# Destination nodes moved from a dense adjacency matrix to gathered groups, 26 nodes and four chunks of edges each

## The edit

Gathered groups: 45 groups of 26 nodes with four chunks instead of 85 groups of 12 nodes with two. 1170 nodes are gathered instead of 1020, in 180 chunks per layer instead of 170; 1955 nodes are left to the dense matrix, in 391 groups of five instead of 421. The last column block has 155 columns instead of 305. The ring still has eight chunks. `fatS` and `msgs` move to a part of SBUF that later stages use again.

```diff
@@ -40,22 +40,23 @@
     XG = [(0, 4), (4, 10), (10, 16), (16, 22), (22, TILES)]
 
 
-    PER, FAT = 5, 12
-    FATS = 85
-    BUNCH = 17
+    PER, FAT, CH = 5, 26, 4
+    FATS = 45
+    BUNCH = 9
     BUNCHES = FATS // BUNCH
     THIN = N - FATS * FAT
     GROUPS = THIN // PER
-    SLOTS = GROUPS + 2 * FATS
+    SLOTS = GROUPS + CH * FATS
     QUAD = 4
     QN = QUAD * PER
     QUADS = -(-GROUPS // QUAD)
     WAVES = -(-SLOTS // P)
+    W128 = WAVES * P
     MC = TILES * PER
     MR = 8
     FULL = E // P
     LCOLS = -(-FULL // P)
-    assert THIN % PER == 0 and FATS % BUNCH == 0 and 2 * BUNCH * FAT <= 512 and QUAD * MC <= 512 and FULL > (LCOLS - 1) * P and E - FULL * P < P and E > 2 * P
+    assert THIN % PER == 0 and FATS % BUNCH == 0 and H * BUNCH * FAT <= 512 and MR % CH == 0 and QUAD * MC <= 512 and FULL > (LCOLS - 1) * P and E - FULL * P < P and E > (CH + 1) * P
     QB = [6, 14, 14, 14, 14, 14, 14]
     QB.append(QUADS - sum(QB))
     NB = len(QB)
@@ -118,9 +119,7 @@
         colsrc = sb("colsrc", [P, P])
         cols = sb("cols", [P, P])
         fill = sb("fill", [P, ROW])
-        fatS = sb("fatS", [P, 2 * FATS, FAT])
-        msgs = sb("msgs", [P, MR, D])
-        idx = sb("idx", [P, 2 * FATS], I32)
+        idx = sb("idx", [P, CH * FATS], I32)
         f_now = sb("f_now", [P, 2, 2])
         f_idx = sb("f_idx", [P, 2], I32)
         gw = sb("gw", [P, H, NE])
@@ -159,7 +158,9 @@
 
         with ExitStack() as gnn:
             X = gnn.enter_context(nc.sbuf_tensor("X", [P, H, NPAD], F32))
-            A = [gnn.enter_context(nc.sbuf_tensor(f"A{i}", [P, TILES * WMAX], F32)) for i in range(2)]
+            A = [gnn.enter_context(nc.sbuf_tensor(f"A{i}", [P, max(TILES * WMAX, 11 * W128)], F32)) for i in range(2)]
+            fatS = gnn.enter_context(nc.sbuf_tensor("fatS", [P, CH * FATS, FAT], F32))
+            msgs = gnn.enter_context(nc.sbuf_tensor("msgs", [P, MR, D], F32))
         with ExitStack() as end:
             end.enter_context(nc.sbuf_tensor("X_above", [P, H, NPAD], F32))
             xres = end.enter_context(nc.sbuf_tensor("xres", [P, H, NPAD], F32))
@@ -170,7 +171,6 @@
         inh, inl = (sb(name, [P, H, USED], F32R) for name in ("inh", "inl"))
 
 
-        W128 = WAVES * P
         slotT = work[:, 0:3 * W128].rearrange("p (k g) -> p k g", k=3)
         hotR = work[:, 2048:4096].rearrange("p (r e) -> p r e", e=P)
         valR = work[:, 4096:4096 + RING * QUAD * MC].rearrange("p (r e) -> p r e", e=MC)
@@ -188,7 +188,7 @@
         rel, hi_f, cmp_f = (edge[:, (4 + k) * W128:(5 + k) * W128].rearrange("p (v e) -> p v e", v=WAVES) for k in range(3))
         at_e = edge[:, 7 * W128:8 * W128].rearrange("p (v e) -> p v e", v=WAVES)
         prep = edge[:, 8 * W128:11 * W128].rearrange("p (k v e) -> p k v e", k=3, v=WAVES)
-        assert LCOLS == 4 and 11 * W128 <= TILES * WMAX
+        assert LCOLS == 4
 
 
         over = work[:, 4096:4096 + 8 * FC].rearrange("p (k c) -> p k c", k=8)
@@ -510,7 +510,7 @@
         @block.gpsimd
         def _(pool):
             nc.gpsimd.iota(bound_i[:, 0:GROUPS], [[PER, GROUPS]], base=0, channel_multiplier=0).then_inc(consts, 1)
-            nc.gpsimd.iota(bound_i[:, GROUPS:SLOTS], [[FAT, FATS], [0, 2]], base=THIN, channel_multiplier=0).then_inc(consts, 1)
+            nc.gpsimd.iota(bound_i[:, GROUPS:SLOTS], [[FAT, FATS], [0, CH]], base=THIN, channel_multiplier=0).then_inc(consts, 1)
             nc.gpsimd.iota(bound_i[:, SLOTS:W128], [[0, W128 - SLOTS]], base=N, channel_multiplier=0).then_inc(consts, 1)
             nc.gpsimd.iota(col_i[:, :], [[P, WAVES]], base=0, channel_multiplier=1).then_inc(consts, 1)
             nc.gpsimd.iota(iota_i[:, :], [[1, P]], base=0, channel_multiplier=0).then_inc(consts, 1)
@@ -562,10 +562,10 @@
             def fat_rows(l):
 
                 pool.wait_ge(hw_stored, 16 * len(XG) * (l + 1))
-                for c in range(2 * FATS):
+                for c in range(CH * FATS):
                     r = c % MR
-                    if c % 2 == 0 and (l or c >= MR):
-                        pool.wait_ge(fat_used, l * FATS + (c - MR) // 2 + 1)
+                    if c % CH == 0 and (l or c >= MR):
+                        pool.wait_ge(fat_used, l * FATS + (c - MR) // CH + 1)
                     nc.gpsimd.indirect_dma_start(
                         out=msgs[:, r, :], out_offset=None, in_=hw_dram,
                         in_offset=bass.IndirectOffsetOnAxis(ap=idx[:, c:c + 1], axis=0),
@@ -585,10 +585,11 @@
                     to = over[:, k, :] if k == WOV else over[:, k, :].bitcast(I32)
                     pool.dma_start(to[0:P - 1, :], of[0:cut].rearrange("(p c) -> p c", c=FC)).then_inc(over_in, 16)
                     pool.dma_start(to[P - 1:P, 0:E - cut], of[cut:E].rearrange("(a c) -> a c", a=1)).then_inc(over_in, 16)
-                for k, n in ((PREV, P), (PREV2, 2 * P)):
+                for k, n in ((PREV, P), (PREV2, CH * P)):
                     to = over[:, k, :].bitcast(I32)
-                    pool.dma_start(to[0:1, n:FC], dst[0:FC - n].rearrange("(a c) -> a c", a=1)).then_inc(over_in, 16)
-                    pool.dma_start(to[1:P - 1, :], dst[FC - n:cut - n].rearrange("(p c) -> p c", c=FC)).then_inc(over_in, 16)
+                    r0, c0 = divmod(n, FC)
+                    pool.dma_start(to[r0:r0 + 1, c0:FC], dst[0:FC - c0].rearrange("(a c) -> a c", a=1)).then_inc(over_in, 16)
+                    pool.dma_start(to[r0 + 1:P - 1, :], dst[(r0 + 1) * FC - n:cut - n].rearrange("(p c) -> p c", c=FC)).then_inc(over_in, 16)
                     pool.dma_start(to[P - 1:P, 0:E - cut], dst[cut - n:E - n].rearrange("(a c) -> a c", a=1)).then_inc(over_in, 16)
                 with pool.Fori(0, F2, 1) as i:
                     pool.wait_ge(f_staged, i + (l * F2 + 1))
@@ -739,14 +740,13 @@
                     pe.wait_ge(late_ready, 1)
                 if j == 0 and (l or u):
                     pe.wait_ge(fat_out, (l * BUNCHES + u) * H)
-                for k in range(2):
-                    c = 2 * g + k
-                    pe.wait_ge(got[c % MR], 16 * (l * len(range(c % MR, 2 * FATS, MR)) + c // MR + 1))
+                for c in range(CH * g, CH * g + CH):
+                    pe.wait_ge(got[c % MR], 16 * (l * len(range(c % MR, CH * FATS, MR)) + c // MR + 1))
                 for fo in range(H):
-                    for k in range(2):
-                        c = 2 * g + k
+                    for k in range(CH):
+                        c = CH * g + k
                         mm = nc.tensor.matmul(bank[EDGE_BANK][:, (fo * BUNCH + j) * FAT:(fo * BUNCH + j + 1) * FAT],
-                                              msgs[:, c % MR, fo * P:(fo + 1) * P], fatS[:, c, :], start=(k == 0), stop=(k == 1))
+                                              msgs[:, c % MR, fo * P:(fo + 1) * P], fatS[:, c, :], start=(k == 0), stop=(k == CH - 1))
                 mm.then_inc(fat_used, 1)
 
             def count_before():
@@ -1202,7 +1202,7 @@
             def fat_hots():
 
                 dve.wait_ge(slot_ready, WAVES)
-                n = 2 * FATS
+                n = CH * FATS
                 io = iota_f[:, 0:FAT].rearrange("p (o e) -> p o e", o=1).broadcast_to([P, n, FAT])
                 at, w = (slotT[:, k, GROUPS:SLOTS].rearrange("p (g o) -> p g o", o=1).broadcast_to([P, n, FAT]) for k in (1, 2))
                 then(nc.vector.tensor_tensor(fatS[:, :, :], io, at, ALU.is_equal))
@@ -1231,12 +1231,12 @@
             nc.vector.tensor_copy(col[:, :], col_i[:, :])
             then(nc.vector.tensor_copy(iota_f[:, :], iota_i[:, :]))
             nc.vector.tensor_scalar(fat[:, :], col[:, :], float(GROUPS), None, ALU.is_ge)
-            then(nc.vector.tensor_scalar(tmp_c[:, :], col[:, :], GROUPS + 0.5, 0.5, ALU.subtract, ALU.mult))
+            then(nc.vector.tensor_scalar(tmp_c[:, :], col[:, :], GROUPS + (CH - 1) / 2.0, 1.0 / CH, ALU.subtract, ALU.mult))
             then(nc.vector.tensor_scalar(tmp_c[:, :], tmp_c[:, :], ROUND, ROUND, ALU.add, ALU.subtract))
             nc.vector.tensor_scalar(nodes_in[:, :], fat[:, :], float(FAT - PER), float(PER), ALU.mult, ALU.add)
             nc.vector.tensor_scalar(lostep[:, :], fat[:, :], float(P), float(P), ALU.mult, ALU.subtract)
             nc.vector.tensor_scalar(keystep[:, :], fat[:, :], -float(PER), float(PER), ALU.mult, ALU.add)
-            then(nc.vector.scalar_tensor_tensor(out=half[:, :], in0=tmp_c[:, :], scalar=-2.0, in1=col[:, :], op0=ALU.mult, op1=ALU.add))
+            then(nc.vector.scalar_tensor_tensor(out=half[:, :], in0=tmp_c[:, :], scalar=-float(CH), in1=col[:, :], op0=ALU.mult, op1=ALU.add))
             nc.vector.tensor_scalar(gnode[:, :], tmp_c[:, :], float(FAT), float(THIN), ALU.mult, ALU.add)
             then(nc.vector.tensor_scalar(half[:, :], half[:, :], float(GROUPS), float(P), ALU.subtract, ALU.mult))
             nc.vector.tensor_tensor(half[:, :], half[:, :], fat[:, :], ALU.mult)
```

## The program it belongs to

```
def _hconv(x, src, dst, ew, w1, b1, w2, b2, g, b):
    h = jax.nn.relu(x @ w1 + b1)
    msg = ew[:, None] * h[src]
    agg = jax.ops.segment_sum(msg, dst, num_segments=x.shape[0])
    h = agg @ w2 + b2
    return jax.nn.relu(_bn(h, g, b))
...
h = _hconv(x, src, dst, ew, c1_w1, c1_b1, c1_w2, c1_b2, c1_g, c1_b)
h = jax.nn.relu(_bn(h, bn1_g, bn1_b))
h = _hconv(h, src, dst, ew, c2_w1, c2_b1, c2_w2, c2_b2, c2_g, c2_b)
h = _bn(h, bn2_g, bn2_b)
return jax.nn.relu(h + residual)
```

## The kernel as it stood

| what | us |
|---|---|
| median of 3 runs | 1089.23 (1089.08 to 1094.13) |
| profiled execution, its time and its span | 1089.07 and 1086.9 |
| PE (TensorE) busy | 941.7 (87%) |
| DVE (VectorE) busy | 481.7 (44%) |
| POOL (GpSimd) busy | 432.0 (40%) |
| aggregation of layer 0 begins | 96.81 |
| aggregation of layer 1 begins | 517.67 |
| a gather's median from issue to landing | 3.0 |

### One profiled run, no edit

How to read it: one execution, slowest core, us unless ns; L and a number is a source line. 1 busy time by engine, 2 the same in 40 slices (tenths; PEclk the granted TensorE clock), 3 DMA queues, 4 the chain that set the end, 5 groups by cost and what they waited for, 6 DMA issues and landing times.

```text
span 1086.9 us, 14552 instructions
## 1 busy us (share of the span) xinstructions
PE 941.7 (87%) x5599; PEld 808.8 (74%) x5599; DVE 481.7 (44%) x1211; ACT 317.8 (29%) x574; POOL 432.0 (40%) x454
## 2 busy tenths in 40 slices
PE   3897999999999999379999999999537149999994
PEld 3567988988999987237788888889523049999993
DVE  4577754645646530502000000000397417788783
ACT  1632212121222220561000000000365137666770
POOL 2503644444454444000566666666200712222323
PEclk9998999999999999689999999999659669999997
DMA  5136546264462636001676666533322562456410
GB/s 166 42 134 234 185 128 238 62 243 164 134 238 65 235 109 211 2 19 58 195 269 194 196 195 200 168 113 95 134 82 70 173 213 91 133 166 206 166 44 7
DMA packets 65937, 156.93 MB, mean 144 GB/s; under 512 B 10055, under 2 KB 41230, under 8 KB 64588
## 3 DMA queue, kind: packets, MB, share of 16 engines
q1 hardware_dynamic: 44300, 100.64, 26.4%
q0 software_dynamic: 20496, 54.30, 16.7%
q10 hardware_dynamic: 1072, 1.05, 0.3%
HBM read 99.16 MB, written 59.17 MB: 146 GB/s over the span
## 4 chain that ended last, share of the span: by engine, by line
PE 81%; DVE 7%; ACT 5%; issue 2%; DMA 2%; POOL 2%; POOLq 0%; SPq 0%; ACTq 0%; DVEq 0%
PE bank L718 33%; PE bank L748 12%; PE bank L694 9%; PE bank L912 8%; PE bank L897 8%; PE bank L681 4%; PE bank L667 4%; ACT X L1049 2%; DMA msgs<-hidden_rows,idx 1%; ACT X L1051 1%; POOL msgs L569 1%; POOL expert_rows L612 1%; DVE X L1393 1%; DVE st L1139 1%; PE bank L757 1%
## 5 line engine op out<-in xcount | busy, mean ns | idle before, releaser
L569 POOL DMA_INDIRECT msgs<-hidden_rows,idx x340 | 329.4, 969 | 353.6 <-PE bank L748 193.5
L718 PE MATMUL bank<-A,rows 128*128 128x280 f32 (+2 forms) x1600 | 412.8, 397 | 6.0 <-issue 5.5
L718 PEld LDWEIGHTS bank<-A,rows 128*128 128x128 f32 x1600 | 277.2, 193 | 54.3 <-issue 5.6
L748 PEld LDWEIGHTS bank<-fatS,msgs 128*128 128x128 f32 x1360 | 178.2, 193 | 17.6 <-issue 3.2
L1344 DVE BATCH_NORM_STATS2 bst<-X 128x6 f32<-128x280 f32 (+3 forms) x104 | 40.6, 407 | 302.8 <-ACT X L970 151.1
L748 PE MATMUL bank<-fatS,msgs 128*128 128x12 f32 x1360 | 164.4, 250 | 1.7 <-DMA msgs<-hidden_rows,idx 1.7
L960 ACT COPY A<-bank 128x500 f32<-128x500 f32 x106 | 60.9, 575 | 248.8 <-PE bank L694 248.8
L1221 DVE TENSOR_TENSOR work<-iota_f,work 128x512 f32<-128x512 f32 x106 | 73.3, 692 | 122.7 <-PE bank L694 121.0
L1223 DVE TENSOR_SCALAR work<-iota_f,work 128x125 f32<-128x125 f32 x421 | 116.4, 348 | 0.0
L694 PE MATMUL bank<-work 128*128 128x125 f32 x842 | 114.1, 279 | 0.0
L694 PEld LDWEIGHTS bank<-work 128*128 128x128 f32 x842 | 108.4, 193 | 6.0
(11 more groups left out here) (187 smaller groups left out, 1038.9 us busy)
## 6 DMA issues: line engine op xcount, KB each, us to landing
adj<-A SPq DMA_DIRECT2D x6, 3500.0 KB, 12.2
A<-adj SPq DMA_DIRECT2D x25, 700.0 KB, 4.3
work<-in_L_ffn_w SPq DMA_DIRECT2D x16, 1024.0 KB, 8.6
expert_rows<-fill SPq DMA_DIRECT2D x32, 257.0 KB
msgs<-hidden_rows,idx POOLq DMA_INDIRECT x340, 3.0
hidden_rows<-rows SPq DMA_DIRECT2D x6, 768.0 KB, 4.4
rows<-expert_rows SPq DMA_DIRECT2D x8, 516.0 KB, 3.9
rows<-expert_rows SPq DMA_DIRECT2D x8, 512.0 KB, 6.2
```

The source lines that it names most:

```text
L569: nc.gpsimd.indirect_dma_start(out=msgs[:, r, :], out_offset=None, in_=hw_dram, in_offset=bass.IndirectOffsetOnAxis(ap=idx[:, c:c + 1], ax ...
L718: mm = nc.tensor.matmul(bank[2 * (m % 2) + fo][:, 0:w], rows[:, hi, fo * P:(fo + 1) * P], A[b % 2][:, hi * w:(hi + 1) * w], start=(hi == 0 ...
L748: mm = nc.tensor.matmul(bank[EDGE_BANK][:, (fo * BUNCH + j) * FAT:(fo * BUNCH + j + 1) * FAT], msgs[:, c % MR, fo * P:(fo + 1) * P], fatS[ ...
```

## A guess before measuring

TensorE was taken to set the end of both aggregation stages, with GpSimd only keeping gathers ahead. Terms of -22 + 6 + 16 us summed to nearly nothing, leaning faster: 1086 us, range 1070 to 1103.

## Timing with the edit

New time over old: 1.0249, so slower.

The kernel became slower: 1118.15 us (median of 4 runs, 1116.13 to 1126.87) beside 1091.68 us of the kernel before in the same runs. The ratio is 1.0249, 95% interval 1.0217 to 1.028. The forecast was 1086 us, with a range of 1070 to 1103.

A forecast was written before the change was run, and what follows sets the result against it.

The forecast's parts named there:

- stalls at the two ends of the aggregation: TensorE waiting for gathers: 5 us at layer 1's start, 3 to 4 us at its end, about 5 us ending layer 0.
- the last of these terms: In the aggregation, the ring holds two groups ahead instead of four, so slow landings cost perhaps 2 us.
- The gain of TensorE: Aggregation and matrix building: dense passes save 25 us, building 7 us, added gathered passes cost 10 us; net gain 22 us.
- The later start: Layer 0's aggregation starts 6 us later: two VectorE mask operations of 2.27 us become 5.2 us each.
- The wait at the start of layer 1: First gathered group arrives 11 us into the aggregation, TensorE reaches step 22 after 6 us: a stall of 5 us.
- The narrow block at the end of layer 0: In the 155-column block TensorE wants a group every 4 us, GpSimd gives one in 5: about 5 us lost.
- The strongest way to the other side: With two groups in the ring, GpSimd paces layer 1 and layer 0 during stores: 1100 us; chance of slower 0.28.

## Afterwards

### Why the prediction was wrong

The prediction said that the change would be worth almost nothing: TensorE gains 22 us in fewer dense passes, and gives it back in a later start, in stalls at the two ends of the aggregation, and "perhaps 2 us" for gathers that land slowly. The kernel became 2.5% slower, and the last of these terms is the one that failed: in layer 0 alone the shorter ring cost 28.3 us, most of it for gathers that land late beside a store.

The main cause: in layer 0, gathers (GpSimd fetches 128 rows in each) that run beside the store of a finished block of the matrix land 7 to 11 us after issue, where the median of all gathers is 2.9 us, and the ring of eight chunks no longer covers that, because it now holds two groups of four instead of four groups of two. TensorE, which executes in order, waited 17.3 us for gathers in layer 0, where it had waited 0.9 us, and ran part of what followed at the lower clock. With a ring of 16 chunks and nothing else altered, the changed kernel took 1079.07 instead of 1118.15 us, 1.3% less than the kernel before, and layer 0's aggregation 331.2 instead of 359.5 us. Without the stores, the same stage took 336.6 us with the short ring. And the kernel before, with only its ring cut from eight chunks to six, took 1125.92 instead of 1091.67 us.

Where the term was mis-sized: the prediction counted that the ring holds two groups "ahead instead of four", but not the time. After the change the gathered products mostly start 7 to 9 us apart in layer 0. A refill is free to start when the group two places earlier has been used, and GpSimd needs about 4 us from there until it starts the fourth gather, at 1.25 us each. The timelines of GpSimd and TensorE show what is left from that start until TensorE wants the group: 7.7 to 8.6 us at the five stores in the middle of the layer, where the gathers took 8.5 to 9.8 us to land, 5.2 us at the first, for a landing of 11.3 us, and 3.1 us at the last, for one of 6.7 us. Before, the products came about 4 us apart, four groups ahead. The second gather of a group then started 11.5 us or more ahead of its use through most of the layer, about as long as the longest landing, 11.4 us; the one wait, 0.9 us, came in the last block, where 9.9 us were left. With six chunks 8.2 to 8.3 us were left at most stores, for landings of 9.4 to 11.0 us. The number of bytes in the ring is the same before and after the change; what shrank is the time between the last gather's start and its use. The kernel before was itself within a few us of this.

The clock was not in the sum at all. After a wait of 6.27 us, 16 passes took 3.58 us, where the same 16 took 1.86 us a little later; the granted clock of layer 0's aggregation was 0.96 after the change and 0.99 before and with the long ring. The levels are 1.2 and 2.4 GHz. The same 2254 passes kept TensorE busy for 342.2 us after the change and for 331.2 us with the long ring of 16 chunks; these 11.0 us and the 17.3 us of waits are the 28.3 us between the short and the long ring. In layer 1 the slower passes are the larger part: of the 9.1 us between the two rings they make 6.5 us (255.4 and 248.9 us busy), the waits the rest. The length of a wait did not tell what followed: in the stretches of 20 us with the waits of 1.70, 1.42, 1.51 and 1.01 us in layer 0 the granted clock stayed 1.00, with one of 0.90 us it was 0.91. The Trainium skill, "TensorE: Matmul & The Clock Gate", section "What's actually happening", says that a gate in front of the array lets through half or all of the clock's pulses, by how busy the engine has been. The trace agrees, with the 16 passes nearly twice as long right after the wait of 6.27 us.

That the stores and the gathers meet is in the rows: the longest landing in layer 0 was 11.3 us with the stores and 6.6 us in the run without them. The Trainium skill, "DMA: Bandwidth & Descriptors", section "Queues, rings and completion order", says that each DMA engine takes turns between the queues that have work for it. By that rule a transfer issued by GpSimd shares the engines with one issued by SyncE, and these two numbers agree with it.

The other steps:

- The gain of TensorE was about right. With the long ring, layer 0's aggregation took 15.4 us less and layer 1's 5.8 us less than before, and 4.1 us of waits for gathers are still in the latter: about 25 us, where 22 were forecast. A 155-column pass took 0.136 us (forecast 0.14), a gathered pass 1.70/16 = 0.106 us. The forecast of 0.129 us was read from a row right behind a wait, 1.03 us for eight passes; most such rows of the kernel before took 0.79 or 0.80 us.
- The later start was right: the two mask operations took 5.0 us each instead of 2.3, and TensorE began the aggregation 6.0 us later.
- The wait at the start of layer 1 was 2.69 us and not 5. That step took the first gathered product to be due at step 22; 31 steps ran ahead of it. That the group would be there 11 us into the stage was right (11.2 us).
- The narrow block at the end of layer 0 cost two waits, 3.68 and 0.83 us; 5 us were forecast, for GpSimd's rate. That the sum is close is partly luck: in the longer wait a gather landed late, 6.7 us after issue, beside the store of a 1.9 MB block. Without the stores the waits in this block were 1.7 us.
- The strongest way to the other side was named as GpSimd's rate, which would make it 1100 us. The direction, the shallow ring and the stores were right, but the rate did not set the pace: with the long ring it starts the same 180 gathers per layer, and layer 1's aggregation takes 253.4 us, less than before. The rate shows only at the two ends of layer 1, where the products came 4.9 to 5.3 us apart, the time of four gathers.
- Two pieces were not foreseen, 3.3 us between the aggregations and 5.6 us after them; they also stand in the run with the long ring (3.1 and 4.7 us). About half is a pause of VectorE, told below. What makes up the rest was not tested.

### What to carry to other kernels

A ring that feeds an in-order engine is measured in time: from the start of a group's last transfer to its use, compared with the longest landing beside the largest other transfer, not with the median. Merging small groups into larger ones at the same ring size shortens that time, by the start of every further transfer of the group and by the coarser release, and the kernel before may have had no slack to lose: cutting its ring by a quarter cost 3.2%. So check the slack before work is regrouped, and count a stall on TensorE as more than its own length, since the passes behind it can run at half the clock: here 17.3 us of waits went with 11.0 us of slower passes.

### What was not expected of the hardware

VectorE pauses ahead of the first operation behind the branch that handles overflowing edges (which is not taken) in all three kernels with 26-node groups that were run, at both layers. In the timeline of the kernel after:

```profile
466.03 0.87 DVE L1378 BATCH_NORM_AGGREGATE bmv<-bst 128x2 f32<-128x78 f32 x2 [2.93 <-issue]
...
806.19 0.87 DVE L1378 BATCH_NORM_AGGREGATE bmv<-bst 128x2 f32<-128x78 f32 x2 [3.07 <-issue]
```

In the two kernels with 12-node groups the idle time at this place is 0.65 and 0.58 us, and the profile puts it down to the statistics before it. The two pauses are worth 2.3 and 2.5 us here; the operation is the same in all of them, and VectorE's program has eight quads fewer ahead of the branch. Whether the pause depends on that was not tested, and its cause stays open.

In the kernel before with six chunks, layer 1's aggregation also took 6.9 us longer (266.1 us), with 0.5 us of waits for gathers but a granted clock of 0.96 instead of 0.99. All of it is in the last, narrow block: the first 240 us of the stage hold nearly the same passes (1348 and 1352) at a clock of 1.00 in both, the rest took 26.1 us at 0.59 instead of 19.2 us at 0.81. The lower clock begins behind a wait of 0.33 us and lasts to the end of the stage (timeline):

```profile
786.10 1.13 PE L718 MATMUL bank<-A,rows 128*128 128x120 f32 x8
...
789.96 1.46 PE L748 MATMUL bank<-fatS,msgs 128*128 128x12 f32 x8 [0.33 <-DMA msgs<-hidden_rows,idx]
791.27 2.04 PE L718 MATMUL bank<-A,rows 128*128 128x120 f32 x8
```

In the kernel before it begins there behind a wait of 0.56 us. Why so short a wait goes with it, when longer ones in layer 0 did not, stays open.
